# Rebuilding the part ahead of the loop in a fused state-space and feed-forward kernel

## The edit

All small inputs are laid out outside the kernel and packed into a few arrays, loaded in the order in which they are needed, each with a semaphore of its own. The S4D planes are made directly in their final layout (heads along the free dimension, 128 wide where they were 64 wide), so their transposes go. The S4 sums are fewer, wider operations. The class tile is broadcast by loads in both layouts, with no matmuls and no transposition by DMA. The running sums of the kernel are made from a masked copy of it and a prefix, in four float32 matmuls. Weight pieces 2 to 5 land in room of their own; pieces 0 to 3 are centred by ScalarE and 4 to 7 by GpSimd; pieces 4 to 6 are turned in step 0 and piece 7 in step 1. The size table is made for 16 heads ahead of the loop and for the other 112 in step 2. A few tiles are placed elsewhere in SBUF.

```diff
...
+    b = a["L0_tok_B"].transpose(1, 2, 0)
+    first = [paired(a["L0_tok_inv_A_real"].T), rows(a["L0_tok_log_dt"]), rows(a["L0_attn_log_step"]), paired(a["L0_tok_A_imag"].T),
+             halves(a["L0_attn_Lambda_ri"]), halves(a["L0_attn_Ct_ri"]), halves(a["L0_attn_q_ri"]), np.zeros((P, 2), np.float32),
+             halves(a["L0_attn_p_ri"]), rows(a["L0_attn_D"])]
+    second = [halves(a["L0_attn_Vc_ri"].transpose(0, 2, 1)), rows(a["L0_attn_Bp"])]
+    third = [b.reshape(P, H), b[:, ::-1].reshape(P, H)]
...
+    cls = a["cls_tok"].reshape(1, L)
+    return {
+        "first": np.concatenate(first, 1),
+        "second": np.concatenate(second, 1),
+        "third": np.concatenate(third, 1),
+        "low_rank": low_rank.reshape(NB, P, AR).transpose(1, 0, 2).reshape(P, NB * AR),
+        "x": x.transpose(4, 5, 1, 2, 3, 0).reshape(P, TILES, 2, TH, C),
+        "cls": cls,
+        "cls_t": cls.reshape(NB, P).T,
+        "w_base": a["L0_ffn_W_base"],
+        "lora_b": a["L0_ffn_lora_B"].reshape(ER, L),
+        "biases": np.concatenate([a["L0_ffn_b_base"], a["L0_ffn_b_router"], a["k_sparse"]]),
+        **{name: a[name] for name in ("k_ident", "k_powers", "k_half", "k_small")},
...
                 sp.dma_start(dst, src).then_inc(S[s], 16)
 
-            load(small[:, 0, 0:N], a["L0_tok_inv_A_real"], "ld_exp")
-            load(small[:, 0, N:N + 1], a["L0_tok_log_dt"].rearrange("(h a) -> h a", a=1), "ld_exp")
-            load(small[:, 0, N + 1:N + 2], raw(a["L0_attn_log_step"], 0, [[0, P], [1, 1]]), "ld_exp")
-            load(sm(1), a["L0_tok_A_imag"], "ld_a")
-
-            load(vc, raw(a["L0_attn_Vc_ri"], 0, [[0, 2], [2 * N, N], [1, 2 * N]]), "ld_s4")
-            load(sm(7), raw(a["L0_attn_Bp"], 0, [[0, P], [1, N]]), "ld_s4")
-            for n, name in enumerate(("L0_attn_Lambda_ri", "L0_attn_Ct_ri", "L0_attn_p_ri", "L0_attn_q_ri")):
-                load(small[:, 4, 2 * n:2 * n + 2], raw(a[name], 0, [[0, 2], [2, N], [1, 2]]), "ld_s4")
-            load(s4_cos, raw(a["k_half"], 0, [[LH, 2], [0, N], [1, LH]]), "ld_s4")
-            load(s4_sin, raw(a["k_half"], L, [[LH, 2], [0, N], [1, LH]]), "ld_s4")
-            load(ssm_b, a["L0_tok_B"], "ld_ssm")
-            load(powers[:, :], a["k_powers"], "ld_ssm")
+            load(first, a["first"], "ld_first")
+            load(second, a["second"], "ld_second")
+            load(s4_cos, raw(a["k_half"], 0, [[LH, 2], [0, N], [1, LH]]), "ld_half")
+            load(s4_sin, raw(a["k_half"], L, [[LH, 2], [0, N], [1, LH]]), "ld_half")
+            load(k_small, a["k_small"], "ld_small")
+            load(cls_columns, a["cls_t"], "ld_clst")
+            load(powers[:, :], a["k_powers"], "ld_third")
+            load(third, a["third"], "ld_third")
+
+            def load_w(i):
+                load(w_raw[i], a["w_base"][i * P:(i + 1) * P, :], f"ld_w{i}")
+
             for i in range(2):
-                load(res[:, i, :], a["L0_ffn_W_base"][i * P:(i + 1) * P, :], f"ld_w{i % 2}")
+                load_w(i)
             load(ident4[:, :], a["k_ident"], "ld_const")
-            load(sm(8, NB), raw(a["k_half"], 0, [[NB, P], [1, NB]]), "ld_s4b")
-            load(sm(9, NB), raw(a["k_half"], L, [[NB, P], [1, NB]]), "ld_s4b")
-            load(small[0:1, 10, 0:1], raw(a["L0_attn_D"], 0, [[1, 1], [1, 1]]), "ld_s4b")
-            load(twiddle, a["k_twiddle"], "ld_s4b")
-            load(router_rows, a["L0_ffn_W_router"], "ld_r")
-
-            def load_w(i):
-                sp.wait_ge(S["w_cent"], i - 1)
-                load(res[:, i % 2, :], a["L0_ffn_W_base"][i * P:(i + 1) * P, :], f"ld_w{i % 2}")
-
-            load_w(2)
-            load_w(3)
-            for k in range(NB):
-
-                load(ar_raw[:, k, 0:ER].rearrange("p (e r) -> p e r", e=E),
-                     raw(a["L0_ffn_lora_A"], k * P * RK, [[RK, P], [L * RK, E], [1, RK]]), "ld_ar")
+            for i in range(2, 6):
+                load_w(i)
+            sp.wait_ge(S["p_chain"], 2)
+            sp.dma_start(raw(kpad, 0, [[P, 1], [1, P]]), zero_row[:, :]).then_inc(S["k_out"], 16)
             for t in (1, 2):
                 load(x_in[:, t % 2, :], x_tiles[:, t - 1, :], f"ld_x{t % 2}")
+            load(ar_flat, a["low_rank"], "ld_ar")
+            load(lora_b, a["lora_b"], "ld_lora")
+            load(biases[:, 0:L + E + E * E + E], raw(a["biases"], 0, [[0, P], [1, L + E + E * E + E]]), "ld_bias")
+            for i in (6, 7):
+                sp.wait_ge(S["w_cent_a"], i - 5)
+                load_w(i)
             sp.wait_ge(S["s4_sum"], 1)
-            load(lora_b, a["L0_ffn_lora_B"].rearrange("e r o -> (e r) o"), "ld_misc")
-            load(cls_row, a["cls_tok"].rearrange("a b l -> (a b) l"), "ld_misc")
-            sp.wait_ge(S["p_chain"], 2)
-            sp.dma_start(raw(kpad, 0, [[P, 1], [1, P]]), zero_row[:, :]).then_inc(S["k_out"], 16)
-            load_w(4)
-
+            load(h1[:, :], raw(a["cls"], 0, [[0, P], [1, L]]), "ld_cls")
             sp.wait_ge(S["s4_ktc"], 1)
             sp.dma_start(raw(kpad, P, [[P, NB], [1, P]]), k_rows).then_inc(S["k_out"], 16)
...
-                for j in range(hi // P):
-                    first = max(lo, j * P)
-                    w = slice(first - j * P, hi - j * P)
-                    pe.matmul(p_a[:, first:hi], ones_r[:, :], t_hi[:, w], start=(j == 0), stop=False)
-                    last = pe.matmul(p_a[:, first:hi], ones_r[:, :], t_lo[:, w], start=False, stop=(j == hi // P - 1))
-                last.then_inc(S["cum_mm"], 1)
+                blocks = slice(4 * bank, 4 * bank + 4)
+                o = p_a[:, 512 * bank:512 * bank + 512]
+                pe.matmul(o, ones[:, :], cum_blocks[:, 512 * bank:512 * bank + 512], start=True, stop=False)
+                last = pe.matmul(o, ones[:, :], bcast(prefix[:, blocks], 2, P), start=False, stop=True)
+            last.then_inc(S["cum_mm"], 1)
...
         p_s = p_f[:, 1024:1536]
-        w_turned = (p_b[:, :], p_f[:, 0:1024])
+        w_turned = tuple({"a": p_a[:, :], "b": p_b[:, :], "f": p_f[:, 0:1024]}[bank] for bank in "abbfbfff")
+        W_BEFORE = {2: 1, 4: 2, 5: 3, 6: 5, 7: 6}
...
             def turn_w(i):
-                pe.wait_ge(S["w_cent"], i + 1)
-                if i >= 2:
-                    pe.wait_ge(S["w_hi_s"], i - 1)
-                    pe.wait_ge(S["w_lo_s"], i - 1)
+                if i < 4:
+                    pe.wait_ge(S["w_cent_a"], i + 1)
+                else:
+                    pe.wait_ge(S["w_cent_p"], i - 3)
+                if i in W_BEFORE:
+                    pe.wait_ge(S["w_hi_s"], W_BEFORE[i] + 1)
+                    pe.wait_ge(S["w_lo_s"], W_BEFORE[i] + 1)
...
             pe.wait_ge(S["ld_const"], 16)
             turn_w(0)
             turn_w(1)
             pe.wait_ge(S["s4_v"], 1)
...
             last.then_inc(S["s4_sum"], 1)
-            pe.wait_ge(S["ld_r"], 16)
+            pe.wait_ge(S["s4_at"], 1)
+            pe.matmul(p_s[:, 64:80], dft_cos, at3[:, NB:3 * NB], start=True, stop=False)
+            pe.matmul(p_s[:, 64:80], dft_sin, at3[:, 0:2 * NB], start=False, stop=True).then_inc(S["s4_b"], 1)
+            pe.wait_ge(S["s4_k"], 1)
+            pe.transpose(p_s[0:NB, 128:256], kern, ident).then_inc(S["s4_kt"], 1)
+            pe.wait_ge(S["cum_in"], 2)
...
+            pe.wait_ge(S["ld_ar"], 16)
             for k in range(NB):
-                last = pe.transpose(p_x[:, E * k:E * k + E], router_rows[:, k * P:(k + 1) * P], ident[0:E, 0:E])
-            last.then_inc(S["r_tr"], 1)
...
+                last = pe.matmul(p_s[:, 256:256 + AR], ones[:, :], ar_raw[:, k, :], start=(k == 0), stop=(k == NB - 1))
+            last.then_inc(S["ar_mean"], 1)
+            pe.wait_ge(S["k_back"], 16)
+            pe.matmul(p_f[:, 0:512], exch, t_rev[:, 0:512], start=True, stop=True)
+            pe.matmul(p_f[:, 512:6 * P], exch, t_rev[:, 512:6 * P], start=True, stop=True).then_inc(S["t_rev"], 1)
+            pe.wait_ge(S["cum_done"], 1)
+            for cols in (slice(0, 4 * P), slice(4 * P, 5 * P)):
+                pe.matmul(p_a[:, cols], exch, t_rev[:, P + cols.start:P + cols.stop], start=True, stop=False)
+                last = pe.matmul(p_a[:, cols], exch, t_rev[:, 3 * P + cols.start:3 * P + cols.stop], start=False, stop=True)
+            last.then_inc(S["t_sum_s"], 1)
             turn_w(2)
...
+            pe.wait_ge(S["t_hi_s"], 1)
+            pe.wait_ge(S["t_first_s"], 1)
+            pe.wait_ge(S["t_split"], 1)
             turn_w(3)
...
-            pe.wait_ge(S["planes_c"], 1)
-            for bank in range(2):
-                last = pe.matmul(p_a[:, 512 * bank:512 * bank + 512], exch, t_rev[:, 512 * bank:512 * bank + 512],
-                                 start=True, stop=True)
-            last.then_inc(S["t_rev"], 1)
-            turn_w(4)
-            pe.wait_ge(S["r_evac"], 1)
-            pe.wait_ge(S["ld_ar"], 16 * NB)
-            for k in range(NB):
```

(298 more changed lines are left out.)

402 lines of the change are left out of this document (130 added, 272 removed).

## What the kernel has to compute

```python
# x (64, 128, 64, 2): C of an S4D kernel, so h is (64, 128, 1024)
h = K_s4d(log_dt, x, B, inv_A_real, A_imag, 1024)   # 2*Re sum_n C_n B_n (exp(dtA_n)-1)/A_n * exp(dtA_n*l)
h = concatenate([broadcast(cls_tok), h], axis=1)    # (64, 129, 1024)
# block 1: a causal convolution along l with one S4 kernel of length 1024, plus D*u
#   K = ifft(c * (k00 - k01 * 1/(1+k11) * k10)).real, k_ij Cauchy sums over 64 states at 1024 roots
h = h + (causal_conv(layernorm(h), K) + D * layernorm(h))
# block 2: a dense layer plus 8 low-rank experts of rank 16, gated by sparsemax of a router
u = layernorm(h)
w = sparsemax(u @ W_router.T + b_router)
h = h + (u @ W_base.T + b_base) + sum_e w_e * (u @ lora_A[e]) @ lora_B[e]
```

## Where the time went without the edit

| what | before |
|---|---|
| time, median of 3 runs | 1511.26 us (1508.83 to 1512.29) |
| time of the profiled execution | 1508.34 us |
| its span | 1506.5 us |
| TensorE (PE) busy | 1435.2 us, 95% of the span |
| VectorE (DVE) busy | 1196.1 us, 79% |
| GpSimd (POOL) busy | 1080.7 us, 72% |
| ScalarE (ACT) busy | 982.2 us, 65% |
| granted TensorE clock, mean | 0.989 |
| DMA | 118.15 MB, mean 78 GB/s |

### One profiled run, no edit

One profiled execution on the slowest core, in us unless ns is written; L12 is line 12 of the kernel. 1 busy time (PEld: TensorE's weight loads), 2 busy tenths in 40 slices (PEclk: granted clock), 3 DMA queues, 4 the chain that ended last, 5 costly groups with the idle time before them and its releaser, 6 DMA issues.

```text
span 1506.5 us, 26112 instructions
## 1 busy us (share of the span) xinstructions
PE 1435.2 (95%) x8538; PEld 1384.6 (92%) x8538; DVE 1196.1 (79%) x2449; ACT 982.2 (65%) x956; POOL 1080.7 (72%) x1274
## 2 busy tenths in 40 slices
PE   1659999999999999999999999999999999999998
PEld 1549999999999999999999999999999999999998
DVE  4767888888888888888888888888888888888863
ACT  2456676667666766676666666676767676766671
POOL 2458777877787777777777778777877787778751
PEclk9969999999999999999999999999999999999999
DMA  3322343334333433343334333433343333333341
GB/s 94 98 63 59 78 87 77 77 77 88 75 77 77 90 73 77 77 90 73 77 79 88 73 77 81 86 73 78 81 85 75 78 81 83 77 79 81 74 81 46
DMA packets 302680, 118.15 MB, mean 78 GB/s; under 512 B 284018, under 2 KB 292603, under 8 KB 302660
## 3 DMA queue, kind: packets, MB, share of 16 engines
q1 hardware_dynamic: 302660, 117.90, 37.0%
HBM read 15.89 MB, written 33.82 MB: 33 GB/s over the span
## 4 chain that ended last, share of the span: by engine, by line
PE 92%; DVE 3%; ACT 2%; DMA 1%; issue 1%; POOL 1%; SPq 0%; DVEq 0%; POOLq 0%
PE p_f L411 20%; PE p_f L412 20%; PE p_f L413 20%; PE p_a L411 6%; PE p_a L413 6%; PE p_a L412 6%; PE p_b L411 3%; PE p_b L412 3%; PE p_b L413 3%; PE p_a L432 2%; DMA g_b<-in_k_half 1%; PE p_b L571 1%; DVE size L269 0%; SPq L299 0%; DMA h_t<-kpad 0%
## 5 line engine op out<-in xcount | busy, mean ns | idle before, releaser
L411 PE MATMUL p_f<-wa_hi,h_hi 128*128 128x386 f32 (+1 forms) x1560 | 536.6, 344 | 2.7 <-issue 1.7
L412 PE MATMUL p_f<-wa_lo,h_hi 128*128 128x386 f32 (+1 forms) x1560 | 529.9, 340 | 0.0
L413 PE MATMUL p_f<-wa_hi,h_lo 128*128 128x386 f32 (+1 forms) x1560 | 529.1, 339 | 0.0
L1101 DVE BATCH_NORM_STATS2 st<-h 128x6 f32<-128x512 f32 x260 | 167.2, 685 | 183.4 <-ACT h L694 176.8
L411 PEld LDWEIGHTS p_f<-wa_hi,h_hi 128*128 128x128 f32 x1560 | 297.0, 190 | 6.1 <-issue 3.1
L412 PEld LDWEIGHTS p_f<-wa_lo,h_hi 128*128 128x128 f32 x1560 | 294.9, 189 | 2.5
L413 PEld LDWEIGHTS p_f<-wa_hi,h_lo 128*128 128x128 f32 x1560 | 294.3, 189 | 0.0
L709 ACT ACTIVATE h_t<-h 128x2048 uint16<-128x2048 uint16 x65 | 124.3, 1912 | 177.7 <-DVE h L1162 177.7
L843 POOL TENSOR_TENSOR g_a<-g_a,g_b 128x1024 f32<-128x1024 f32 x64 | 154.1, 2408 | 46.1 <-DVE g_b L1116 46.1
L806 POOL TENSOR_TENSOR power<-wave,size 128x128 f32<-128x128 f32 x64 | 29.6, 462 | 198.2 <-ACT wave L602 198.2
L895 POOL TENSOR_TENSOR h_lo<-h_t,h_hi 128x1024 fp32r<-128x1024 f32 x65 | 156.8, 2412 | 13.6 <-ACT h_hi L726 13.6
(11 more groups left out here) (175 smaller groups left out, 3139.9 us busy)
## 6 DMA issues: line engine op xcount, KB each, us to landing
out<-res SPq DMA_DIRECT2D x129, 256.0 KB, 3.0
x_in<-in_x SPq DMA_DIRECT2D x64, 128.0 KB, 2.1
res<-in_L_ffn_W_base SPq DMA_DIRECT2D x8, 512.0 KB, 3.5
h_turned<-h_halves SPq DMA_TRANSPOSE x65, 4.3
h_turned<-h_t SPq DMA_TRANSPOSE x65, 4.3
biases<-in_L_ffn_lora_A SPq DMA_DIRECT2D x8, 64.0 KB, 2.9
h<-in_L_ffn_lora_B SPq DMA_DIRECT2D x1, 512.0 KB
h_t<-kpad SPq DMA_DIRECT2D x1, 512.0 KB, 5.0
```

The costliest lines, as they stand in the source:

```text
L411: pe.matmul(o, x_hi, y_hi, start=start, stop=False)
L412: pe.matmul(o, x_hi, y_lo, start=False, stop=False)
L413: return pe.matmul(o, x_lo, y_hi, start=False, stop=stop)
L1101: ins = dve.bn_stats(st[:, s, half, :], src[:, 512 * half:512 * half + 512])
```

## On the chip

Run time went up by 3.2%.

The changed kernel takes 1558.12 us (1557.42 to 1558.57, 4 runs) where the kernel before takes 1510.68 us: a ratio of 1.0323, with a 95% interval of 1.0311 to 1.0336. It is 47 us slower; the forecast was 1493 us, faster. The profiled execution has a span of 1556.8 us against 1506.5.

A forecast was written before the change was run, and what follows sets the result against it. The prediction took never-idle TensorE as the bound, so only an earlier start could help: about 18 us gained, perhaps 2 lost again, from 131 us on nothing changed in the loop; 1493 us, range 1477 to 1505.

The forecast's parts named there:

- The loop's work stays the same, so only the start can give time: Whole kernel: TensorE is never idle in the loop, so only when it becomes continuously busy counts; about 18 us gained.
- The start's first part: Serial chain ahead of step 0: earlier loads and shorter work bring step 0 from 85.02 us to near 60.
- sine half-tables: Loads at the start: asked for third and fourth, behind two packed loads, they land at about 10 us instead of 21.8.
- kernel's transpose: Ahead of step 0 on TensorE: comes near 34 us instead of 51.22, 17 us earlier.
- four full-precision matmuls of the running sums: Prefix sums ahead of step 0: about 0.8 us an instruction of the four in 3.24 us, about 6.5 us against 4.5.
- the way back through memory: Ahead of step 0: the return of 5.02 us stays and now shares its queue with over 7 MB of earlier loads.
- The start's second part: Step 0 to the first feed-forward product: step 0 lasts longer, the product comes at 95 to 104 us instead of 117.4.
- Turning pieces 4 to 7: Weight tiles in steps 0 and 1: 1 to 2 us each, with centring, high and low parts around it; TensorE waits there.
- The rest of the size table: Step 2: together with the clock rising late, loses perhaps 2 us of the gain.
- The sum itself: Whole kernel: about 18 us gained, perhaps 2 lost again, predicted time 1493 us.
- The rival that was named: Steps 0 and 1: four-engine wait chain eats the 17 to 25 us, load queue delays return; about 1515 us; slower 0.04.

## Review

### Why the prediction was wrong

The main cause, shown by runs: the Exp for the remaining 112 heads, placed in step 2 right ahead of the loop, puts two activation-table loads (ACT_TABLE_LOAD, which ScalarE's Exp and Sin need here) of 1.28 us each into every body of the loop, 29 times. A body of two steps grows from 42.96 to 44.55 us, 29 x 1.59 = 46 us, and the kernel is 47.4 us slower (1558.1 against 1510.7 us). With a Sin of 128x1 elements added behind that Exp the changed kernel takes 1514.4 us and has no load in the loop; with an Exp of 128x1 elements added to the kernel before, in the same place, that kernel takes 1554.8 instead of 1508.2 us.

Point by point:

- The step that failed is the first: "The loop's work stays the same, so only the start can give time". The loop's program did stay the same in the source. But what ScalarE runs ahead of the loop decides which loads of activation tables stand in it. In the kernel before, the last load ahead of the loop was for a Sin (at 82.5 us), and the loop, which calls Sin and Copy, had none. With an Exp last ahead of it, every body opens with a load, at the Copy, and has a second ahead of the Sin. The Trainium skill states a rule that bears on this ("ScalarE activation tables: per-element evaluation and per-set limits", Table sets in the compiler and the runtime): the compiler's back end places table loads block by block, by the longest run of functions that one set serves. The runs fit such a rule: one tiny call ahead of the loop switched both loads on or off. They do not show the compiler's reasons, nor why the first load stands at a Copy.
- What a load costs. The trace has 1283 ns for each, as the Trainium skill has it ("ScalarE: Activation LUTs", What ACT_TABLE_LOAD costs). In ScalarE's order it costs 1.41 us: the Copy starts 1.71 us behind the start of the operation ahead of it with the load, and 0.30 us behind it without. The same section of the Trainium skill adds about 1380 ns of draining to a switch, 2.66 us in all; the measurement here gives 1.41 us, and it decides.
- Why 2.57 us of loads in a body cost 1.6. The load ahead of the Sin was nearly free, because ScalarE waited 1.24 us there anyway for VectorE's angle: the stretch between two opening Copies that has this load grew by 0.16 us (21.46 to 21.62). The load ahead of the Copy came through in full: the stretch that has it grew by 1.44 us (to 22.90), and VectorE's wait for that Copy, ahead of its statistics, from 2.8 to 4.2 us. This is read from the trace; no run took out one load alone. Before, the chain that ended last was 92% TensorE; now VectorE has 45% of it and ScalarE 25%. So the other engines had next to nothing to spare at that Copy, and a TensorE that was never idle did not tell it.
- The start's first part was forecast well at its end, in part by luck. The first load landed at 3.4 us. The sine half-tables were put at 10 us and landed at 16.9: asked for 5.3 us earlier than before (2.4 against 7.7 us), they took as long (14.4 against 14.1). So the kernel's transpose came at 39.5 us where 34 were said. From there to step 0 it was 21 us and not the 26 that were said, so that step 0 began at 60.7 us (60 said). The four full-precision matmuls of the running sums took 6.1 us (6.5 said), and the way back through memory took 3.6 us, 5.0 before, where a delay was feared; TensorE did not wait for it.
- The start's second part was mis-sized. The first feed-forward product was put at 95 to 104 us and came at 111.3. Turning pieces 4 to 7 inside steps 0 and 1 was priced at 1 to 2 us a piece; but each piece also stands in VectorE's and ScalarE's order. TensorE stood still for 10.5 us ahead of this product until the low part of piece 7, behind step 1's statistics on VectorE, was there; with piece 7 turned in step 0, the product came at 106.2 us and the kernel gained 4.8 us.
- The rest of the size table was put at "perhaps 2" us, together with the clock. It cost 6.0 us: with its Exp left out (and with it the values of 112 heads) the kernel takes 1508.5 instead of 1514.4 us. ScalarE had no gap of 5.8 us in which to hide it. The clock came on top. Behind the wait of 10.5 us the granted clock was 0.50 from 111 to 117 us, where the kernel before had 1.00 behind its first feed-forward product, and 18 matmuls took 0.32 us each instead of 0.18; that is an estimate of 2.5 us, and no run tried it alone.
- With both of these out of the way (piece 7 turned in step 0, that Exp left out) the kernel takes 1504.0 against 1509.4 us. So even the rebuilt start alone is worth 5.4 us, not 18. Step 0 begins 24 us earlier, and most of that is spent on TensorE's waits in steps 0 and 1, among them 7.2 us for the low part of a weight piece and 11.4 us for that of h1. How much of the difference each of the two holds was not tried.
- The sum itself: 18 us gained and 2 lost, from 1511 us, are 1495 us, not 1493.

The rival that was named, a chain over four engines in steps 0 and 1 that eats the gain, together with a delayed return through memory, gave 1515 us, and the changed kernel without its table loads in the loop takes 1514.4. The chain was there, but the nearness of the numbers is partly luck: 6.0 us of it are the Exp of step 2, and the return was not delayed. The forecast had no place for anything in the loop.

### What to carry to other kernels

Before an activation is moved to the last stretch ahead of a loop, or between its peeled steps (the first steps, written out ahead of it), ask which function ScalarE ran last on each way into the loop's body. Where they belong to different tables, loads can appear in every body; here one tiny call of the loop's own function behind the moved one took them out again. In a profile, compare the counts of ACT_TABLE_LOAD by line between two kernels before anything else: a count near the number of bodies is the finding. Work taken out of the start and put into the first steps is free only where each in-order engine has a gap of its length there; a lead at the first tile (16.3 us here) is no gain until it has come through to the steady loop (3.8 us one tile later).

### What the runs showed of the hardware and was not expected

In a loop in which TensorE shows 300.00 of 300.00 us busy, 1.41 us more ahead of one Copy on ScalarE, once in two steps, made the step longer by 1.44 us: there was nothing to spare at that place. A load that fell into a wait of 1.24 us made its step only 0.16 us longer. A switch of the table costs 1.28 us for the load and 1.41 us in ScalarE's order.

In the chain of waits of the changed kernel (start, duration, what), behind a wait of 5.4 us that ended at 168.6 us, TensorE's matmuls ran slower for about 3 us, 0.43 us for 512 columns against 0.24 in the steady loop. The mean granted clock was 0.50, the lower of its two levels, from 168.5 to 172 us, and 1.00 from 172 to 176 us. So an idle gap is paid for once more behind it:

```profile
168.58 0.76 PE p_b L454
169.34 0.43 PE p_b L455
169.77 0.43 PE p_b L456
...
171.80 0.32 PE p_f L455
...
173.89 0.18 PE p_f L454
```
